# A prologue with two reorderings: the modulation ahead of the low part of Wq, and two signs four slots later

## The chip, the core and the metric

The kernel runs on one core of a Trainium2 chip. Its engines are TensorE (matmuls into the accumulators in PSUM), VectorE (DVE), ScalarE (ACT), GpSimd (POOL) and SyncE (SP, which here issues every transfer). Each engine runs its own list of instructions in order; they wait for one another by semaphores. The time is device microseconds of one execution.

## The reference

One transformer layer with adaptive layer norm, for 16 batches of 256 tokens of width 128, all in float32:

```
mod = silu(c) @ wmod               # per batch: sa, ca, ga, sb, cb, gb
ga, gb: magnitude at least 0.25, sign kept
h = layernorm(x) * (1 + ca) + sa
x = x + ga * (attention(h) @ Wo + bo)      # 16 heads of 64, 4 key/value heads, rotary q and k
h = layernorm(x) * (1 + cb) + sb
x = x + gb * ffn(h)                # gelu(h @ bw1.T + b1) @ bw2.T + b2
bw = mean(|w|) per row * sign(w)   # both weights of the ffn are binarized
```

## The kernel before, in words

Every batch goes through a preparing part (layer norm, transposition, projection to q, k and v, rotation, transposition of q and k per head, the row maxima of the scores) and an attention part (scores, exponentials, product with v, normalisation, output projection). The code runs in steps; in each step the attention of one batch stands beside the preparation of the next. Step -1 is preparation alone, step 0 is the attention of batch 0 with the preparation of batch 1, and so on in a loop; the feed-forward part follows at the end. A step has eight slots, and the list SLOTS gives the order of the units in each: `xT` is the transposition of the normalised tokens, `qkv` a projection with its rotation, `kt` and `qt` transpositions of k and q, `s` the raw scores whose maximum is taken, `mT` the transposition of those maxima, `S` the scores that go into the exponential, `m` a product with v. Each engine walks the same list and does its own part of each unit. A unit of which a step has no use is left out: in step -1 slot 0 has xT0, slot 1 qkv02 and qkv12, slot 2 qkv00 and qkv10, slot 3 kt0, slot 4 kt1, slot 5 statistics, qt0, qkv01 and qt1, slot 6 s0 to s3, qkv11, qt2 and mT0, slot 7 qt3 and the normalisation. Step 0 begins with s4, the first scores (S0), s5, s6, the second scores (S1) and s7, later mT1.

Full float32 precision is put together from rounded parts: a high part that ACT rounds and a low part, the difference, that DVE or POOL subtracts. So Wq and Wkv lie in w_all, their high parts in w_hi (L571, L575) and their low parts in w_lo (L744), and a projection is three products (L944, L945, L946); the first waits for h_lo (L763), the low part of the normalised, modulated tokens. These are made by ACT from xT0 with the modulation (h_t, L586), then h_hi (L589).

Before the steps DVE makes the low parts of Wkv and Wq, then copies the modulation out of PSUM (L747, written by L899 on TensorE), adds 1 to two of its six parts (L750), and clears w_all behind 2 x 512 columns (L753), where the maxima will lie. ACT waits for the end of the shifts before its first step.

The rotation of a projection takes DVE two products (L777, L779), POOL a sum (L523), ACT a rounding (L622, the high part) and POOL a subtraction (L527). In step -1 ACT does that rounding at the end of the slot. ACT also takes the transposed k (L599, L601) and q (L604) out of PSUM, and the transposed maxima (L611), which SP sends to q_him_all (L425). TensorE waits for that transfer ahead of the first scores of a quarter (L998).

The signs of the two weights of the feed-forward part are made once. ACT's signs() (L628, L629) writes them into a tile that step 0's second slot will use for probabilities; it runs in step -1 behind the slot SIGNS_AT, after that slot's roundings. TensorE's signs() (L1036, L1038) transposes them, four blocks each, into o_ps at the end of step -1, after slot 7, and waits for both signs first. At the beginning of step 0 ACT takes the transposed signs out of PSUM (L634, L635), and only then does the first exponentials (L672).

Of the kernel before, what the change touches and what calls it, by code (L numbers as in the profile page):

```python
# [40 lines left out]
INNER = HEADS * DH  # L41
PAIRS = HEADS // 2
QK = HEADS + KV
WIDE = (HEADS + 2 * KV) * DH
# [76 lines left out]
TAIL_AT = {("yT", 0): 7, ("zT", 0): 9}  # L121


SIGNS_AT, SECOND_GATE_AT = 2, 4

SPLIT_PAIRS = (1, 3, 4, 5, 7)

# [135 lines left out]
def adaln_layer(nc, x, wq, wkv, wo, bo, w1, b1, w2, b2, c, wmod, cos, sin, out):  # L263
    ctx = ExitStack()
    with ctx:
# [438 lines left out]
        def _(dve):  # L704
# [34 lines left out]
            dve.tensor_tensor(c_silu[:, :], c_sb[:, :], c_silu[:, :], ALU.mult).then_inc(silu_ready, 1)  # L739
            normalise_tokens(1, 0)  # L740

            for n, cols in enumerate((slice(INNER, WIDE), slice(0, INNER))):
                dve.wait_ge(w_hi_ready, n + 1)
                dve.tensor_tensor(w_lo[:, cols], w_all[:, cols], w_hi[:, cols].bitcast(F32), ALU.subtract).then_inc(w_lo_ready, 1)  # L744

            dve.wait_ge(mod_ps, 1)
            dve.tensor_copy(mod[:, :, :], o_ps[1][:, 0:6 * B].rearrange("p (k b) -> p k b", k=6)).then_inc(mod_raw, 1)  # L747
            dve.wait_ge(mod_raw, 1)
            for k in (1, 4):
                ins = dve.tensor_scalar(mod[:, k, :], mod[:, k, :], 1.0, None, ALU.add)  # L750
            ins.then_inc(mod_shifts, 1)
            dve.wait_ge(w_lo_ready, 1)
            dve.memset(w_all[:, 2 * FF:WIDE], 0.0).then_inc(neg_max_zero, 1)  # L753

# [377 lines left out]
```

## Time and profile before

| | |
|---|---|
| runs | 680.43, 682.64, 682.78 us; median 682.64 |
| profiled execution | 683.84 us, its span 681.8 us |
| TensorE matmul busy | 643.5 us, 94% of the span |
| ScalarE, VectorE, GpSimd busy | 545.9, 454.2, 440.7 us |
| mean granted TensorE clock | 0.985 |

The span is from the first to the last instruction of the profiled execution. Busy times of engines overlap, so that they can't be added; the chain that ended last follows back, from the last instruction, what each instruction waited for, and so shows what sets the time. A row of a timeline gives start, duration, engine, line, operation, what is written from what, a count, and in brackets the idle time ahead and what ended it.

### The profile page before, as it was taken

To read this page: it belongs to the slowest core of one execution; us is meant where nothing else is said; L and a number is where in the kernel's file an instruction comes from. 1 tells how busy PE (TensorE), PEld (TensorE's weight loads), DVE (VectorE), ACT (ScalarE), POOL (GpSimd) and SP (SyncE) were. 2 spreads that over 40 slices of the span, in tenths; PEclk is the share of its full clock that TensorE was granted. 3 is DMA by queue.
4 is the path that set the end of the run, shared out by engine and by line. 5 is a ranking of instruction groups with operands and counts; after the bars stand their busy time and mean duration, and the time that the engine had idled before them with its cause. 6 is when DMAs were issued, how large, how long until landed. Compare 5 with 4: busy or idle time off the path is not lost.

```text
span 681.8 us, 12524 instructions
## 1 busy us (share of the span) xinstructions
PE 643.5 (94%) x3349; PEld 499.2 (73%) x3349; DVE 454.2 (67%) x937; ACT 545.9 (80%) x1147; POOL 440.7 (65%) x397
## 2 busy tenths in 40 slices
PE   4498999999999999999999999999999999988997
PEld 3476777777777777877777777777777877656896
DVE  6474767677676767675767677676767676555672
ACT  3478888788888888888888788888888888767786
POOL 1557676869677676767676869677676767543120
PEclk9698999999999999999999999999999999998999
DMA  8212323333333333323323333333323323322211
GB/s 231 46 33 47 76 53 82 76 79 78 78 78 71 77 72 78 69 57 74 79 51 78 78 79 78 78 78 75 78 67 79 75 61 72 79 64 48 70 40 46
DMA packets 35162, 49.62 MB, mean 73 GB/s; under 512 B 14129, under 2 KB 24385, under 8 KB 35137
## 3 DMA queue, kind: packets, MB, share of 16 engines
q1 hardware_dynamic: 35136, 49.31, 31.6%
q8 instruction: 12, 0.20, 0.1%
q14 instruction: 14, 0.11, 0.0%
HBM read 21.24 MB, written 2.36 MB: 35 GB/s over the span
## 4 chain that ended last, share of the span: by engine, by line
PE 89%; ACT 3%; DMA 2%; issue 2%; DVE 2%; POOL 1%; SPq 0%; DVEq 0%; POOLq 0%; ACTq 0%
PE o_ps L1027 15%; PE o_ps L1017 12%; PE score_ps L998 9%; PE unit_ps L970 9%; PE score_ps L1000 8%; PE unit_ps L959 8%; PE unit_ps L979 8%; PE o_ps L1083 4%; PE unit_ps L944 4%; PE unit_ps L946 3%; PE unit_ps L945 3%; PE unit_ps L974 1%; PE unit_ps L1060 1%; PE unit_ps L1061 1%; DMA w_all<-in_L_attn_Wq 1%
## 5 line engine op out<-in xcount | busy, mean ns | idle before, releaser
L537 POOL TENSOR_TENSOR probs_lo<-probs,probs_hi 128x512 fp32r<-128x512 f32 x160 | 202.5, 1286 | 15.1 <-ACT probs_hi L675 15.1
L523 POOL TENSOR_TENSOR rot_sum<-rot_a,rot_b 128x512 f32<-128x512 f32 (+1 forms) x96 | 105.0, 1100 | 163.9 <-DVE rot_b L779 163.6
L787 DVE TENSOR_REDUCE w_all<-unit_ps 128x2 f32<-128x512 f32 x256 | 167.5, 685 | 56.1 <-PE unit_ps L970 53.7
L672 ACT ACTIVATE probs<-score_ps 128x512 f32<-128x512 f32 x256 | 150.0, 594 | 10.8 <-PE score_ps L1000 9.7
L959 PEld LDWEIGHTS unit_ps<-ident_r,qk_rot 128*128 128x128 f32 x640 | 108.7, 194 | 52.2 <-issue 32.2
L959 PE MATMUL unit_ps<-ident_r,qk_rot 128*128 128x128 f32 x640 | 134.1, 295 | 9.5 <-ACT k_lo L601 6.8
L527 POOL TENSOR_TENSOR qk_rot<-rot_sum,qk_rot 128x512 fp32r<-128x512 f32 (+1 forms) x96 | 116.9, 1231 | 1.5 <-ACT qk_rot L622 1.5
L998 PE MATMUL score_ps<-q_hilo,k_hi 128*128 128x512 f32 x256 | 107.5, 420 | 9.2 <-issue 8.4
L970 PEld LDWEIGHTS unit_ps<-k_hi,q_hilo 128*128 128x128 f32 x512 | 87.4, 191 | 25.4 <-issue 8.5
L1000 PE MATMUL score_ps<-q_him_all,k_lo 65*128 65x512 f32 x256 | 101.4, 396 | 0.0
L970 PE MATMUL unit_ps<-k_hi,q_hilo 128*128 128x256 f32 x512 | 100.0, 298 | 0.2 <-DVE rot_b L779 0.2
L777 DVE TENSOR_TENSOR rot_a<-unit_ps,cos_sb 128x512 f32<-128x512 f32 (+1 forms) x96 | 57.3, 597 | 64.1 <-PE unit_ps L946 63.1
L604 ACT ACTIVATE q_hilo<-unit_ps 128x512 fp32r<-128x512 f32 x128 | 77.0, 601 | 28.6 <-PE unit_ps L959 27.9
L1017 PE MATMUL o_ps<-probs,v_whole 128*65 128x512 f32 x192 | 95.4, 592 | 0.0
L675 ACT ACTIVATE probs_hi<-score_ps 128x512 fp32r<-128x512 f32 x160 | 95.0, 594 | 0.0
L808 DVE TENSOR_TENSOR o_t<-o_un,o_t 128x512 f32<-128x512 f32 x64 | 66.4, 1059 | 34.5 <-DMA o_t<-recip_rows 34.5
L684 ACT ACTIVATE o_un<-o_ps 65x512 f32<-65x512 f32 x128 | 74.9, 585 | 1.7 <-PE o_ps L1027 0.9
L1027 PE MATMUL o_ps<-probs_hi,v_hi 128*65 128x512 f32 x160 | 63.2, 397 | 0.2 <-ACT probs_hi L675 0.2
L998 PEld LDWEIGHTS score_ps<-q_hilo,k_hi 128*128 128x128 f32 x256 | 48.5, 189 | 17.7 <-issue 11.5
L1027 PE MATMUL o_ps<-probs_hi,v_lo 128*65 128x512 f32 x160 | 59.4, 404 | 0.0
L779 DVE TENSOR_TENSOR rot_b<-unit_ps,sin_sb 128x512 f32<-128x512 f32 (+1 forms) x96 | 56.9, 592 | 0.0
L1027 PE MATMUL o_ps<-probs_lo,v_hi 128*65 128x512 f32 x160 | 56.5, 411 | 0.4 <-POOL probs_lo L537 0.4
(107 smaller groups left out, 998.6 us busy)
## 6 DMA issues: line engine op xcount, KB each, us to landing
q_him_all<-q_hilo SPq DMA_DIRECT2D x64, 256.0 KB
o_t<-recip_rows SPq DMA_DIRECT2D x64, 256.0 KB, 3.9
o_un<-o_un SPq DMA_DIRECT2D x32, 256.0 KB, 2.9
out_x<-w_all SPq DMA_DIRECT2D x16, 128.0 KB, 1.8
xa<-in_L_attn_x SPq DMA_DIRECT2D x3, 640.0 KB, 7.5
q_him_all<-neg_max_t SPq DMA_DIRECT2D x64, 4.0 KB
w_all<-in_L_attn_Wq SPq DMA_DIRECT2D x1, 512.0 KB, 5.2
w_sb<-in_L_ffn_w SPq DMA_DIRECT2D x2, 256.0 KB, 3.0
```

Of the source, the lines that this page charges most:

```text
L523: pool.tensor_tensor(total, rot_a[k % 2][:, 0:heads, :], rot_b[k % 2][:, 0:heads, :], ALU.add).then_inc(rot_summed, 1)
L527: pool.tensor_tensor(low, total, high.bitcast(F32), ALU.subtract).then_inc(rot_ready, 1)
L537: pool.tensor_tensor(probs_lo[s % 2][:, jc, :, :], probs[s % 2][:, jc, :, :], probs_hi[s % 2][:, jc, :, :].bitcast(F32), ALU.subtract).the ...
L672: ins = act.activation(probs[s % 2][:, jc, :, :].rearrange("p h i -> p (h i)"), score_ps[jc][:, :], ACT.Exp, scale=SCALE)
L675: ins = act.activation(probs_hi[s % 2][:, jc, :, :].rearrange("p h i -> p (h i)"), score_ps[jc][:, :], ACT.Exp, scale=SCALE)
L787: dve.tensor_reduce(neg_max[u[1] // 4][:, first:first + C], ps[:, :].rearrange("p (c j) -> p c j", c=C), AX.X, ALU.max, negate=True).then_ ...
L959: ins = pe.matmul(ps[:, part * P:(part + 1) * P], qk_rot[:, ch, first + h, :, :].rearrange("p t d -> p (t d)"), ident_r[:, :], start=True, ...
L970: ins = pe.matmul(ps[:, ch * N:(ch + 1) * N], q_hilo[par][:, h, ch * P:(ch + 1) * P], k_hi2[par][:, g, :], start=True, stop=True)
L998: pe.matmul(ps[:, :], k_hi2[par][:, g, js], q_hilo[par][:, hs, :].rearrange("p h i -> p (h i)"), start=True, stop=False)
L1000: pe.matmul(ps[:, :], k_lo1[par][:, g, js], q_him[s // 2 % 2][0:DH + 1, s % 2 * 2:s % 2 * 2 + 2, :].rearrange("p h i -> p (h i)"), start=F ...
L1017: ins = pe.matmul(o_ps[i][0:DH + 1, :], v_whole[par][:, jc, g, :], probs[i][:, jc, :, :].rearrange("p h i -> p (h i)"), start=jc == 0, sto ...
L1027: ins = pe.matmul(o_ps[i][0:DH + 1, :], v[par][:, jc, g, :], p[i][:, jc, :, :].rearrange("p h i -> p (h i)"), start=part == 0, stop=part == 5)
```

## The change

DVE does the low part of Wkv, then the modulation, then the low part of Wq, then the clearing of w_all; before, both low parts stood ahead of the modulation. SIGNS_AT goes from 2 to 6, so ACT's two signs stand behind slot 6 of step -1 and that slot's rounding, and ahead of slot 7. No instruction is added or taken away.

```
--- before.py
+++ after.py
@@ -121,7 +121,7 @@
 TAIL_AT = {("yT", 0): 7, ("zT", 0): 9}
 
 
-SIGNS_AT, SECOND_GATE_AT = 2, 4
+SIGNS_AT, SECOND_GATE_AT = 6, 4
 
 SPLIT_PAIRS = (1, 3, 4, 5, 7)
 
@@ -739,16 +739,18 @@
             dve.tensor_tensor(c_silu[:, :], c_sb[:, :], c_silu[:, :], ALU.mult).then_inc(silu_ready, 1)
             normalise_tokens(1, 0)
 
-            for n, cols in enumerate((slice(INNER, WIDE), slice(0, INNER))):
+            def low_weights(n, cols):
                 dve.wait_ge(w_hi_ready, n + 1)
                 dve.tensor_tensor(w_lo[:, cols], w_all[:, cols], w_hi[:, cols].bitcast(F32), ALU.subtract).then_inc(w_lo_ready, 1)
 
+            low_weights(0, slice(INNER, WIDE))
             dve.wait_ge(mod_ps, 1)
             dve.tensor_copy(mod[:, :, :], o_ps[1][:, 0:6 * B].rearrange("p (k b) -> p k b", k=6)).then_inc(mod_raw, 1)
             dve.wait_ge(mod_raw, 1)
             for k in (1, 4):
                 ins = dve.tensor_scalar(mod[:, k, :], mod[:, k, :], 1.0, None, ALU.add)
             ins.then_inc(mod_shifts, 1)
+            low_weights(1, slice(0, INNER))
             dve.wait_ge(w_lo_ready, 1)
             dve.memset(w_all[:, 2 * FF:WIDE], 0.0).then_inc(neg_max_zero, 1)
```

## Rows read from the trace of the kernel before

**Rows 1.** The chain that ended last, by engine (the page)
```profile
PE 89%; ACT 3%; DMA 2%; issue 2%; DVE 2%; POOL 1%; SPq 0%; DVEq 0%; POOLq 0%; ACTq 0%
```

**Rows 2.** The chain in order of time, start of the span (start us, us, what)
```profile
10.21 0.18 DVE mod L747
...
11.85 0.44 DVE h_lo L763
...
22.82 0.52 ACT probs L628
23.34 0.52 ACT probs L629
...
27.47 0.69 PE unit_ps L959 x2
...
35.84 1.85 DMA q_him_all<-neg_max_t
...
38.30 0.23 PE score_ps L1000
...
40.85 0.30 PE unit_ps L974
```

**Rows 3.** Timeline of TensorE, then VectorE, 7 to 12 us (start, us, engine, line, operation)
```profile
7.09 2.74 PE L899 MATMUL o_ps<-c_t,probs 128*128 128x16 f32 x12 [0.96 <-ACT c_t L573]
...
8.99 1.23 DVE L744 TENSOR_TENSOR w_lo<-w_all,w_hi 128x1024 fp32r<-128x1024 f32 x1 [1.29 <-ACT w_hi L575]
10.13 0.25 DVE L747 COPY mod<-o_ps 128x96 f32<-128x96 f32 x1
10.42 0.25 DVE L750 TENSOR_SCALAR mod<-mod 128x16 f32<-128x16 f32 x2
10.71 0.48 DVE L753 MEMSET w_all<- 128x512 f32 x1
11.85 0.42 DVE L763 TENSOR_TENSOR h_lo<-h_t,h_hi 128x256 fp32r<-128x256 f32 x1 [0.65 <-ACT h_hi L589]
```

**Rows 4.** Timeline of TensorE, then ScalarE, 20 to 28 us
```profile
20.89 1.08 PE L959 MATMUL unit_ps<-ident_r,qk_rot 128*128 128x128 f32 x8 [2.73 <-POOL qk_rot L527]
27.47 0.69 PE L959 MATMUL unit_ps<-ident_r,qk_rot 128*128 128x128 f32 x2 [5.50 <-ACT k_lo L601]
...
23.25 0.61 ACT L629 ACTIVATE probs<-w_sb 128x512 f32<-128x512 f32 x1
```

**Rows 5.** Timeline of TensorE, ScalarE, then VectorE, 34 to 41 us
```profile
34.92 1.09 PE L959 MATMUL unit_ps<-ident_r,qk_rot 128*128 128x128 f32 x4
35.81 0.86 PE L1036 MATMUL o_ps<-ident,probs 128*128 128x128 f32 x4
36.51 0.60 PE L1038 MATMUL o_ps<-ident,probs 128*128 128x128 f32 x4
36.86 0.48 PE L970 MATMUL unit_ps<-k_hi,q_hilo 128*128 128x256 f32 x2
...
37.02 0.63 ACT L622 ACTIVATE qk_rot<-rot_sum 128x512 fp32r<-128x512 f32 x1 [1.21 <-POOL rot_sum L523]
37.56 0.58 ACT L604 ACTIVATE q_hilo<-unit_ps 128x512 fp32r<-128x512 f32 x1
...
37.38 0.69 DVE L787 TENSOR_REDUCE w_all<-unit_ps 128x2 f32<-128x512 f32 x1 [0.31 <-PE unit_ps L970]
38.81 1.89 DVE L787 TENSOR_REDUCE w_all<-unit_ps 128x2 f32<-128x512 f32 x3 [0.74 <-PE unit_ps L970]
```

**Rows 6.** Windows: length, busy by engine (x instructions), then TensorE clock, DMA
```profile
22.00:23.00 1.00, 0.00 (x0) 0.00 (x0) 0.00 (x0) 0.81 (x2) 1.00 (x2) 0.83 0.00 0
27.40:35.80 8.40, 8.12 (x31) 7.35 (x32) 5.25 (x10) 2.58 (x6) 3.33 (x4) 0.50 0.16 32
36.00:37.00 1.00, 1.00 (x10) 1.00 (x9) 1.00 (x1) 0.00 (x0) 0.99 (x1) 0.84 0.00 0
```

**Rows 7.** Timeline of ScalarE near 50 us
```profile
50.23 0.27 ACT L611 ACTIVATE neg_max_t<-unit_ps 8x128 fp32r<-8x128 f32 x1 [1.98 <-PE unit_ps L974]
```

More of the change, by code:

```diff
@@ L121 @@
 TAIL_AT = {("yT", 0): 7, ("zT", 0): 9}
-SIGNS_AT, SECOND_GATE_AT = 2, 4
+SIGNS_AT, SECOND_GATE_AT = 6, 4
 SPLIT_PAIRS = (1, 3, 4, 5, 7)
@@ L740, in _, with low_weights @@
             normalise_tokens(1, 0)
-            for n, cols in enumerate((slice(INNER, WIDE), slice(0, INNER))):
+            def low_weights(n, cols):
                 dve.wait_ge(w_hi_ready, n + 1)
                 dve.tensor_tensor(w_lo[:, cols], w_all[:, cols], w_hi[:, cols].bitcast(F32), ALU.subtract).then_inc(w_lo_ready, 1)
+            low_weights(0, slice(INNER, WIDE))
             dve.wait_ge(mod_ps, 1)
@@ L751, in _ @@
             ins.then_inc(mod_shifts, 1)
+            low_weights(1, slice(0, INNER))
             dve.wait_ge(w_lo_ready, 1)
```

## The prediction

> **What bounds the kernel now.** I read the page's chain first. TensorE holds 89% of it, and the lines of the prologue are hardly there, so a change in the prologue can only shift the start of that long TensorE stretch [rows 1]. The chain in order of time then shows what the first 41 us wait for; there TensorE is mostly the one that waits [rows 2, 3]. Three places in it are touched. The low part of Wq (8.99, 1.23 us) stands ahead of the modulation (10.21), and both stand ahead of h_lo (11.85). The two signs are two pieces of 0.52 us each (22.82 and 23.34) ahead of the k evictions, which release TensorE at 27.47. And the transfer of the first maxima, issued at 35.84, is what TensorE waits for before its first scores; three reductions on DVE later the chain reaches the second maxima transpose at 40.85, and from there the chain stays on TensorE until ACT's step at 50.23 [rows 7]. I take the start of that transpose, 40.85, as the mark: what shifts it shifts the end.
>
> **The modulation ahead of the low part.** DVE has to wait for the six products with wmod, which end at 7.09 + 2.74 = 9.83 [rows 3]. From there, with durations of the rows: copy at 9.87, 0.25; the two shifts 0.04 later, 0.25, so until 10.41. The shifts began at 10.42 and would begin at 10.16, so ACT's h_t and h_hi gain 0.26. But the low part of Wq now follows the shifts on DVE, and behind it stand the clearing of the maxima tile and only then h_lo. That is 10.41 + 1.23 + 0.48 = 12.12 with full durations, and 10.33 + 1.14 + 0.40 = 11.87 if each starts as early as the copy started after the low part (1.14 behind its start, [rows 3]) and the others overlap by the same 0.08. h_lo started at 11.85. So the 0.65 us in which DVE sat idle ahead of h_lo is filled and overrun: the edit costs between 0.02 and 0.39 (0.04 of gap at each of three joints added to the upper sum), and I take 0.20, the middle, since the rows hold joints of both kinds. Below nothing would need the products to end earlier than modelled by more than the overlap; I keep -0.10 as the end. What depends on the low part itself is not reached: it ends near 11.6, ahead of h_lo, and the first projection waits for h_lo. The five gate operations behind h_lo move with it. The whole chain up to the signs is then 0.20 late.
>
> **The signs out of slot 2.** ACT is done with the last rotation's high part and would begin the k evictions where the first sign began, at 22.82 in the chain; the two signs were 2 x 0.52 = 1.04 us of it [rows 2]. Nothing else holds the evictions: the eight transposes for k ended at 20.89 + 1.08 = 21.97 [rows 4]. So the restart of TensorE moves from 27.47 to 27.47 - 1.04 + 0.20 = 26.63, and with it all that hangs on it, 0.84 earlier: the q evictions, the maxima, their transfer to q_him (issued at 35.00, no longer late for the scores), and the last rotation's high part on ACT, 37.02 to 36.18 [rows 5]. SP's queue issues in the same order and only earlier; POOL's subtractions likewise.
>
> **The signs behind slot 6.** On ACT slot 6 ends with that high part, which waits for POOL's sum, so the idle 1.21 us ahead of it is not filled by the signs; they come after it. Start 36.18 + 0.54 (what the high part and the following eviction are apart, 37.02 to 37.56) = 36.72; the second sign starts 0.52 later and takes 0.61 [rows 4], so it ends at 37.85; TensorE follows 0.04 later, as at the other joints. Queued behind them on ACT are the eviction of qt3 (37.76 against 37.56), the two evictions of the transposed signs and the first exponentials. On TensorE the eight sign transposes stand between the preparing step and step 0, in order, and wait for both signs. Before, they ran at 35.81 with the signs long there. Now TensorE has done its last qt3 product at 36.01 - 0.84 = 35.17 and stands until 37.89. Behind the transposes stand s4, the first scores, s5, s6, s7: so this wait takes the place of the one that ended with the transfer.
>
> How long are the transposes? The second four stand 36.86 - 36.51 = 0.35 us ahead of s4, at the higher clock; the first four took 0.70, while the clock rose [rows 5, 6]. Eight are 0.70 us at 2.4 GHz and 1.40 at 1.2 GHz. I take the slower, because the same first four met the lower clock, and because TensorE now idles 2.7 us right ahead of them; I keep the faster as an end. Then s4 starts at 37.89 + 1.40 = 39.29 (38.59 at the faster), where it started at 36.86. DVE's reduction of s4 follows 0.52 later (37.38), four reductions at 1.89 / 3 = 0.63 are 2.52, and the transpose of the maxima follows 0.14 after the last (38.81 + 1.90 to 40.85): 39.29 + 3.18 = 42.47, against 40.85. **Sum: +1.62 us; +0.92 with the faster transposes.** By parts: -1.04 for the signs, +0.20 for the modulation, and +2.46 for what the new wait adds.
>
> The profiled execution is 683.84 us (span 681.8, so 2.04 around it) and would become 685.46. It lies 1.20 above the median of the runs shown, 682.64; I add the difference to the median: **684.3 us**.
>
> **Rivals.** (1) The clock stays low into step 0. For it: the record falls to 0.5 between 22 and 23, shortly after TensorE stopped, and comes back only between 36 and 37 [rows 6], some 8.9 us after TensorE began again at 27.47; in the changed kernel TensorE works only from 26.63 to 35.17 and then stands. Against it: the pause of 2.73 us ahead of 20.89, as long as the new one, did not slow what followed (eight in 1.08 us, while two took 0.69 after the pause of 5.50) [rows 4]. The price: a score product takes 0.23 on the chain [rows 2], and a unit s, two products of half its width, as much; at half the clock 0.46. s4, two score products, s5, s6, two score products and s7 are eight of these, 3.68; the last one's end is 0.25 later (s4's 0.48 less 0.23, [rows 5]), then a reduction 0.63 and 0.14: 4.70 after 39.29 is 43.99, +3.1 us, 685.8. The Trainium skill (TensorE: Matmul & The Clock Gate, section HAM oscillation) tells of a kernel whose short bursts of matmuls, each followed by a wait, come back to the throttled clock and start cold. By that rule this rival holds, 685.8; by the row of the 2.73 us pause the faster end of my sum does, 683.6.
> (2) On the other side: TensorE's pause shrinks from 5.50 us to 4.46 (it begins 0.20 later and ends 0.84 earlier), and the stretch after the restart runs at 2.4 GHz. Its place is what was 27.4 to 35.8. There TensorE is busy 8.12 of 8.40 us at a clock of 0.50 [rows 6]; half of that is 4.06, but DVE's 5.25 busy us and the exchanges with ACT stay as long. I count a third of the 4.06 as saved, 1.35, an estimate. Then the sum is 0.92 - 1.35 = -0.4: 682.2, below today's median. It decides from the point at which that gain exceeds 0.92. For it: the pause of 2.73 us did not slow what followed, and 4.46 lies between that and 5.50 [rows 4]. Against it: the record fell within about a microsecond of 21.97, long before 26.63 [rows 6].
> (3) The change moves what it says but step 0 swallows it: ACT has an idle 1.98 us ahead of 50.23 [rows 7], and the end would stay, 682.6. Against it: that idle time waits for TensorE itself (the third maxima transpose), and TensorE is in the chain there; the idle time moves with it.
>
> **How the numbers follow.** My forecast has 0.55, with 683.3 to 684.6 as its own range; rival 1 has 0.22, rival 2 0.11, rival 3 0.12. The range goes from rival 2's 682.2 to rival 1's 685.8, with 0.6 on either side, a quarter of the 2.35 by which the runs shown differ: 681.6 to 686.4. About 0.5% (3.4 us) is what a measurement of this kernel tells from no change; slower than 686.05 needs rival 1 and a little more, 0.12; faster than 679.2 would need a gain that no case here has, 0.02; within it 0.86.
>
> **What would show it.** In the changed trace: h_t's start before 10.5 and h_lo's start at or after 11.87 (right: the modulation is paid back on DVE; h_lo at 11.6 would be wrong). The k evictions directly behind the last high part, and TensorE's restart near 26.6. On ACT the signs near 36.7; TensorE's transposes released by the second sign, not before 37.5; the first scores no longer released by a DMA. The maxima transpose that stood at 40.85 near 42.5. The prediction is wrong if the transposes are released before 36.8, if TensorE's pace is at the higher clock before 33, or if the mark moves and the span does not.

## The result, and the profile after

The changed kernel takes 684.76 us (median of 20 runs, 682.13 to 687.60) against 682.37 (20 runs, 680.43 to 683.48). The ratio is 1.0038, 95% interval 1.0025 to 1.0052: slower by 2.6 us by the ratio (the two medians are 2.4 apart), with all of the interval above 1, and by less than half a per cent. The forecast was 684.3, 1.7 us above the median then shown; its own range ended at 684.6, and rival 1 stood at 685.8.

The timeline of the changed kernel's ScalarE (ACT) and VectorE (DVE) at the first edit; it answers [rows 3]:

```profile
5.94 0.63 ACT L571 ACTIVATE w_hi<-w_all 128x512 fp32r<-128x512 f32 x1 [3.10 <-DMA w_all<-in_L_attn_Wkv]
...
9.47 0.26 DVE L748 COPY mod<-o_ps 128x96 f32<-128x96 f32 x1 [2.17 <-PE o_ps L901]
9.76 0.25 DVE L751 TENSOR_SCALAR mod<-mod 128x16 f32<-128x16 f32 x2
9.92 1.22 DVE L744 TENSOR_TENSOR w_lo<-w_all,w_hi 128x1024 fp32r<-128x1024 f32 x1
11.20 0.48 DVE L755 MEMSET w_all<- 128x512 f32 x1
11.60 0.36 DVE L765 TENSOR_TENSOR h_lo<-h_t,h_hi 128x256 fp32r<-128x256 f32 x1
```

DVE runs without idle time from the copy to h_lo: the low part of Wq and the clearing now stand between the shifts and h_lo, and the wait of 0.65 us for h_hi is gone. h_lo itself is 0.25 earlier than in [rows 3], 11.60 for 11.85; why is told below.

The timeline of TensorE, ACT and DVE around the signs; it answers [rows 4, 5]:

```profile
26.30 0.69 PE L961 MATMUL unit_ps<-ident_r,qk_rot 128*128 128x128 f32 x2 [3.61 <-ACT k_lo L601]
...
33.75 1.09 PE L961 MATMUL unit_ps<-ident_r,qk_rot 128*128 128x128 f32 x4
37.57 0.66 PE L1038 MATMUL o_ps<-ident,probs 128*128 128x128 f32 x4 [2.73 <-ACT probs L629]
38.07 0.90 PE L1040 MATMUL o_ps<-ident,probs 128*128 128x128 f32 x4
38.62 0.77 PE L972 MATMUL unit_ps<-k_hi,q_hilo 128*128 128x256 f32 x2
...
42.99 0.30 PE L976 MATMUL unit_ps<-ident,w_all 128*128 128x128 f32 x1
...
35.85 0.63 ACT L622 ACTIVATE qk_rot<-rot_sum 128x512 fp32r<-128x512 f32 x1 [1.21 <-POOL rot_sum L523]
36.38 0.61 ACT L628 ACTIVATE probs<-w_sb 128x512 f32<-128x512 f32 x1
36.91 0.61 ACT L629 ACTIVATE probs<-w_sb 128x512 f32<-128x512 f32 x1
37.43 0.57 ACT L604 ACTIVATE q_hilo<-unit_ps 128x512 fp32r<-128x512 f32 x1
...
39.44 0.69 DVE L789 TENSOR_REDUCE w_all<-unit_ps 128x2 f32<-128x512 f32 x1 [3.54 <-PE unit_ps L972]
40.72 2.13 DVE L789 TENSOR_REDUCE w_all<-unit_ps 128x2 f32<-128x512 f32 x3 [0.59 <-PE unit_ps L972]
```

TensorE restarts 1.17 us earlier, finishes its last product for qt3 1.17 earlier, and then stands 2.73 us for the second sign: `[2.73 <-ACT probs L629]`, where no such wait was in [rows 5]. The idle 1.21 us ahead of L622 on ACT is untouched; the signs come behind it. The second maxima transpose, the mark of the prediction, comes at 42.99 instead of 40.85, 2.14 later.

The windows of the same stretch (length; busy by engine; the last three columns are the clock of TensorE, the share of the DMA engines and GB/s):

```profile
36.00:38.00 2.00, 0.43 (x4) 0.43 (x5) 0.00 (x0) 2.00 (x4) 1.27 (x1) 1.00 0.01 2
38.00:40.00 2.00, 2.00 (x11) 1.86 (x9) 0.56 (x1) 0.99 (x2) 0.00 (x0) 0.56 0.46 92
40.00:42.00 2.00, 2.00 (x10) 1.80 (x9) 1.41 (x3) 0.78 (x3) 0.00 (x0) 0.59 0.19 39
```

After the pause the clock falls, at 38.2, in the middle of the transposes, and comes back near 41.6: from s4 to the second scores, most of what the mark waits for, TensorE runs at 1.2 GHz. In [rows 6] it had just risen at this place.

One thing looks wrong at first: the mark is 2.14 later, yet the span of this profiled execution, 681.1, is shorter than that before, 681.8. The transposed maxima on ACT (start, duration, line) show where the shift goes, first in the kernel before, then in the changed one, then in a second trace of the changed one (the first of the two further traces below):

```profile
60.51 0.27 ACT L611 ACTIVATE neg_max_t<-unit_ps 8x128 fp32r<-8x128 f32 x1
69.75 0.25 ACT L611 ACTIVATE neg_max_t<-unit_ps 8x128 fp32r<-8x128 f32 x1
```

```profile
62.74 0.27 ACT L611 ACTIVATE neg_max_t<-unit_ps 8x128 fp32r<-8x128 f32 x1
70.57 0.25 ACT L611 ACTIVATE neg_max_t<-unit_ps 8x128 fp32r<-8x128 f32 x1
```

```profile
63.22 0.27 ACT L611 ACTIVATE neg_max_t<-unit_ps 8x128 fp32r<-8x128 f32 x1
72.50 0.25 ACT L611 ACTIVATE neg_max_t<-unit_ps 8x128 fp32r<-8x128 f32 x1
```

Up to 60 us the whole shift is there, 2.23 and 2.71. Over the next piece the kernel before takes 9.24 us, the changed one 7.83, its second trace 9.28. The windows of this piece say why:

```profile
60.00:64.00 4.00, 3.47 (x11) 2.82 (x12) 0.60 (x1) 2.46 (x6) 0.52 (x1) 0.57 0.02 3
```

```profile
60.00:64.00 4.00, 2.41 (x10) 1.43 (x11) 0.35 (x1) 3.93 (x10) 2.79 (x3) 1.00 0.00 0
```

The trace before (first window) has the clock down for 3.4 us here, the changed one's first trace (second window) has it up, and the second trace has it down again from 63.1 to 66.5. This second fall costs 1.4 us; it stands in the one trace of the kernel before and in two of the three traces of the changed kernel. Like with like, before against the second trace, the shift goes on whole: 2.75 at 72.5, and still 2.72 at the last transposed maxima, 607.46 us in the kernel before. The first trace is 0.86 behind there. Then the kernel before has one more fall, which neither of these two traces of the changed kernel has (windows of the kernel before, then of the second trace):

```profile
624.00:628.00 4.00, 4.00 (x18) 3.35 (x17) 2.70 (x16) 1.23 (x3) 0.84 (x2) 0.65 0.31 66
```

```profile
624.00:628.00 4.00, 2.91 (x19) 2.51 (x18) 2.22 (x12) 3.42 (x9) 1.37 (x2) 1.00 0.09 17
```

Behind it the spans end at 681.8, 681.1 and 682.9: the changed kernel makes up 1.6 us in either trace. So the shift of the mark does reach the end, and two falls, one missing near 62 and one near 625, hide it in the profiled pair. Each is worth about 1.5 us, so two single spans can't be compared to better than that here, and the medians are what counts.

### The profile page after: what moved, and what is told of

The parts are those of the page before. It is cut to its first block, busy times and chain, and to the rows that moved or that the text cites. A ratio compares the mean times of both kernels' runs of the same rounds, so it can differ in the third digit from the quotient of the medians.

```text
span 681.1 us, 12524 instructions
## 1 busy us (share of the span) xinstructions
PE 643.5 (94%) x3349; PEld 499.6 (73%) x3349; DVE 453.2 (67%) x937; ACT 546.1 (80%) x1147; POOL 440.8 (65%) x397
## 4 chain that ended last, share of the span: by engine, by line
PE 87%; ACT 3%; DVE 3%; DMA 3%; issue 2%; POOL 1%; SPq 1%; DVEq 0%; ACTq 0%; POOLq 0%
PE o_ps L1029 15%; PE o_ps L1019 12%; PE score_ps L1000 9%; PE unit_ps L972 9%; PE score_ps L1002 8%; PE unit_ps L961 8%; PE unit_ps L981 8%; PE unit_ps L946 4%; PE unit_ps L948 3%; PE unit_ps L947 3%; PE o_ps L1085 3%; PE unit_ps L976 1%; ACT k_hi L599 1%; DMA recip_rows<-recip 1%; DMA o_t<-recip_rows 1%
## 5 line engine op out<-in xcount | busy, mean ns | idle before, releaser
L604 ACT ACTIVATE q_hilo<-unit_ps 128x512 fp32r<-128x512 f32 x128 | 77.0, 601 | 27.2 <-PE unit_ps L961 26.3
```

## The experiments

What had to be told apart: which of the two edits makes the loss; whether it is the wait of TensorE or the clock that falls in it; and whether another place for the signs keeps the 1 us that leaving slot 2 is worth.

**The modulation alone.** The changed kernel with SIGNS_AT at 2.

```
-SIGNS_AT, SECOND_GATE_AT = 6, 4
+SIGNS_AT, SECOND_GATE_AT = 2, 4
```

> The modulation ahead of the low part of Wq, signs left at slot 2. My theory (h_lo stands behind the low part and the clearing either way): between 0.6 us faster and 0.3 us slower than before, by which of the two weight transfers lands later, so a ratio of 0.999 to 1.0005; h_lo starts 4.9 us after the first product with wmod, as in the changed kernel. Rival (this edit carries part of the loss of 2.4 us): at least 0.8 us slower than before.

Measured: 682.49 us (12 runs) against 682.79, ratio 0.9991, interval 0.9972 to 1.0009. Nothing that can be told from no change, and the rival's 0.8 us (1.0012) lies outside. h_lo started 4.91 us after the first product with wmod (6.55 to 11.46), as expected.

**The signs alone.** The kernel before with SIGNS_AT at 6.

```
-SIGNS_AT, SECOND_GATE_AT = 2, 4
+SIGNS_AT, SECOND_GATE_AT = 6, 4
```

> Signs behind slot 6, modulation in its old place. My theory (the wait for the signs on TensorE is the whole loss): about 2.4 us slower than before, 684.8 for 682.4, with runs spread over 5 us as in the changed kernel; the sign transposes are released by the second sign after an idle time on TensorE of about 2.7 us. Rival (the two edits make the loss together): under 1.2 us slower.

Measured: 685.93 us (683.00 to 688.38) against 682.79, ratio 1.0041, interval 1.0019 to 1.0063. Its TensorE (timeline):

```profile
37.68 0.66 PE L1036 MATMUL o_ps<-ident,probs 128*128 128x128 f32 x4 [2.73 <-ACT probs L629]
...
43.09 0.30 PE L974 MATMUL unit_ps<-ident,w_all 128*128 128x128 f32 x1
```

The same wait, the same mark to 0.1 us, and a loss of the same size. As far as these intervals tell, the signs make all of it; the rival's 1.2 us (1.0018) lies just outside.

**Fillers in the wait.** The changed kernel, with products into the bank that the transposes overwrite:

```
+                for _ in range(6):
+                    pe.matmul(o_ps[0][:, :], w_hi[:, 0:P], w_hi[:, 0:512], start=True, stop=True)
                 pe.wait_ge(signs_ready, 2)
```

> The changed kernel with six additional products of 512 columns into the first product bank on TensorE, ahead of its wait for the signs; their result is overwritten by the transposes. Theory of the clock (half the runs lose 2 to 3 us more because TensorE's clock falls in the idle 2.7 us and stays low into step 0): the fillers hold the clock, the upper half of the runs (685.4 to 687.6) goes, median 683.3, 0.9 us over before. Rival (the spread has another cause, and the wait alone costs 2.4): median 684.5 to 685, spread as in the changed kernel; or, if the fillers are still running when the signs are there, up to 0.5 us above it.

Measured: 683.62 us (682.01 to 686.03) against 682.79, ratio 1.0007, interval 0.9989 to 1.0026. Ten of its twelve runs lie at 684.5 or below, where ten of the twenty of the changed kernel did, and four of the twelve of the kernel with the signs alone. The interval just touches that of the changed kernel (1.0025 to 1.0052), so the times make the gain likely; the trace shows where it comes from. TensorE in it (timeline):

```profile
34.23 1.59 PE L1037 MATMUL o_ps<-w_hi 128*128 128x512 f32 x6
37.42 0.66 PE L1040 MATMUL o_ps<-ident,probs 128*128 128x128 f32 x4 [1.59 <-ACT probs L629]
37.92 0.60 PE L1042 MATMUL o_ps<-ident,probs 128*128 128x128 f32 x4
38.27 0.48 PE L972 MATMUL unit_ps<-k_hi,q_hilo 128*128 128x256 f32 x2
...
41.53 0.30 PE L976 MATMUL unit_ps<-ident,w_all 128*128 128x128 f32 x1
```

The signs are still waited for, and the transposes start within 0.15 us of where they did without fillers. But the record stays at 1.00 to 42 us, the transposes take 0.85 us instead of 1.05, and from s4 to the mark it is 3.26 us instead of 4.37. The mark is at 41.53: 0.68 behind the kernel before, 1.46 ahead of the changed one. Of these 1.46, 0.15 is the earlier start of the transposes and 1.31 is the clock: about three fifths of the 2.14 at the mark. The other two fifths are the wait, less what leaving slot 2 gave.

**Transposes behind slot 0.** The changed kernel; TensorE's transposes and ACT's evictions of them both moved from the joint between the steps to behind slot 0 of step 0:

```
-                    if st.number == -1 and s == PAIRS - 1:
+                    if st.number == 0 and s == 0:
                         signs()                       # TensorE
...
-                if st.number == 0:
-                    signs_transposed()
...
+                    if st.number == 0 and s == 0:
+                        signs_transposed()            # ScalarE
```

> The changed kernel, signs still behind slot 6, but TensorE transposes them only behind slot 0 of step 0, and ACT takes them out of PSUM there. Theory (the loss is made where TensorE waits for the signs ahead of step 0): nothing waits for the signs, the first scores start near 36.8 on their transfer, the second maxima transpose near 40 to 40.5 instead of 43.0, and the time is 0.3 to 1.0 us below the kernel before. Rival (ACT's two signs ahead of the eviction of qt3 are what delays step 0, wherever the transposes stand): the second maxima transpose stays above 42 and the time 2 us above before.

Measured: 684.93 us against 683.30, ratio 1.0023, interval 1.0005 to 1.0042. This theory fell. TensorE (timeline):

```profile
36.39 0.47 PE L1000 MATMUL score_ps<-q_hilo,k_hi 128*128 128x512 f32 x1 [1.44 <-DMA q_him_all<-neg_max_t]
...
37.89 0.77 PE L972 MATMUL unit_ps<-k_hi,q_hilo 128*128 128x256 f32 x2 [0.55 <-ACT q_hilo L604]
...
40.15 1.06 PE L1038 MATMUL o_ps<-ident,probs 128*128 128x128 f32 x4
...
43.25 0.43 PE L976 MATMUL unit_ps<-ident,w_all 128*128 128x128 f32 x1
```

The first scores did start on their transfer, at 36.39, and nothing waits for the signs any more. But TensorE has two other pauses instead, 1.44 for the transfer and 0.55 for the eviction of qt3, which stands behind the signs on ACT; the clock falls near 37.4 and stays down for 6.8 us, and the eight transposes, 1.57 us at that clock, now stand in the middle of step 0's work. The mark is at 43.25, where the rival had it. Signs ahead of slot 7 cost on ACT too, and the clock has to be looked after wherever the pause is put. How much each of the two took here was not separated.

**Signs behind slot 5.** The kernel before with SIGNS_AT at 5.

```
-SIGNS_AT, SECOND_GATE_AT = 2, 4
+SIGNS_AT, SECOND_GATE_AT = 5, 4
```

> Signs behind slot 5, where ACT sat idle 2.17 us ahead of the eviction of qt2, modulation in its old place. My theory (leaving slot 2 is worth 1.04 us; what costs is that the transposes wait): the transposes don't wait, 0.8 to 1.3 us faster than before, 681.3, and the spread of the runs no larger than before's 3 us. Rival (what is gained ahead of the scores is lost to the transfer or to DVE): same as before within 0.3 us. Second rival (any later place of the signs costs): slower by 1 us or more.

Measured: 682.58 us against 682.79, ratio 0.9995, interval 0.9975 to 1.0015. The time doesn't settle it: 0.3 us better, and anything from 1.7 better to 1.0 worse would fit. The trace is clear (timeline of ACT, then TensorE):

```profile
31.86 0.62 ACT L628 ACTIVATE probs<-w_sb 128x512 f32<-128x512 f32 x1
32.38 0.61 ACT L629 ACTIVATE probs<-w_sb 128x512 f32<-128x512 f32 x1
33.99 0.60 ACT L604 ACTIVATE q_hilo<-unit_ps 128x512 fp32r<-128x512 f32 x1 [1.00 <-PE unit_ps L959]
...
34.32 0.62 PE L1036 MATMUL o_ps<-ident,probs 128*128 128x128 f32 x4
...
36.75 0.47 PE L998 MATMUL score_ps<-q_hilo,k_hi 128*128 128x512 f32 x1 [1.13 <-DMA q_him_all<-neg_max_t]
...
39.77 0.30 PE L974 MATMUL unit_ps<-ident,w_all 128*128 128x128 f32 x1
```

The signs fill idle time of ACT (1.00 us is still left of 2.17), the transposes wait for nothing, the first scores wait for their transfer as in [rows 2], and the mark is 1.08 ahead of the kernel before, 39.77 for 40.85, still 1.09 ahead at 59.4. That is the 1.04 us of the two signs, kept.

**Fillers in the whole prologue.** The kernel with the signs behind slot 5, and TensorE filled: 16 transposes of the identity at its start, and products with w_hi into the first product bank, 4 ahead of the first projection, 6 ahead of kt0, 10 ahead of qt0.

```
...
+                if st.number == -1 and part == 0 and u in (("qkv", 0, 2), ("kt", 0), ("qt", 0)):
+                    if u[0] == "qkv":
+                        pe.wait_ge(w_hi_ready, 1)
+                    warm({"qkv": 4, "kt": 6, "qt": 10}[u[0]])
```

> Signs behind slot 5, modulation in its old place, and TensorE filled where it idles in the prologue: 16 transposes of the identity before the first one, 4 products of 512 columns ahead of the first projection, 6 ahead of kt0, 10 ahead of qt0, all into the first product bank, their results overwritten. Theory of the clock: the stretch from the first projection to the first scores runs at 2.4 GHz, the second maxima transpose comes 1.5 to 3 us before that of the signs-at-slot-5 kernel, 39.77, and the time is 2 to 4 us below the kernel before, 679 to 680.5. Rival (DVE, ACT and POOL set the pace of this stretch and the fillers get into the way): within 0.7 us of the signs-at-slot-5 kernel.

Measured: 681.79 us against 683.30, ratio 0.9977, interval 0.9953 to 1.0001; its mark at 38.37. The gain of 1.6 us is below the 2 to 4 expected, and the interval just touches 1.

> The kernel before with the same fillers, signs at slot 2. Theory of the clock: 1 to 3 us below the kernel before; the restart of TensorE stays at its wait for the k evictions, near 27.2, and what follows is faster. The fillers end 5.5 us into a longer pause, so that the clock may fall again: then 0.5 us. Rival (no gain from the clock): within 0.4 us of before.

The same fillers with the signs at slot 2: 683.84 against 683.30, ratio 1.0004, interval 0.9984 to 1.0023. By the time the rival is right: no gain. Its mark is 1.15 ahead of before (39.70), and 0.9 still stands at 85 us, but by 98 it is 0.5 behind; the trace shows TensorE idle 1.5 us near 90 with no releaser. The filled kernel with the signs behind slot 5 loses its lead in its trace too: 2.48 at 60 us, 1.56 at 98, 0.06 at 114, with pauses of TensorE of 1.04 us near 89 (no releaser) and 1.23 us at 109 (ahead of first scores that wait for the maxima's transfer). Why stays open, and so does how much of a lead made in the prologue reaches the end.

**All three together.** Signs behind slot 5, the fillers, and DVE's order as in the changed kernel.

> Signs behind slot 5 with the fillers, and the modulation ahead of the low part as in the changed kernel. Theory: the modulation's order is worth nothing measurable, so the time is that of the filled kernel without it within its interval, 0.9953 to 1.0001 of before, 681.0 to 682.5. Rival (the earlier h_t adds its 0.3 us, and the fillers carry it on): 0.996 or less.

Measured: 681.45 us against 682.83, ratio 0.9972, interval 0.9953 to 0.9990: faster than the kernel before by 1.9 us by the ratio (the medians are 1.4 apart) and, by the two ratios, than the changed one by 4.5. Against the filled kernel without the modulation (0.9977) no difference can be told; the rival's 0.996 is inside the interval and not shown. The fillers don't hold the clock to the end. In this trace TensorE still waits 2.11 us for the k evictions, the restart runs fast, and the windows have the clock falling near 27.5:

```profile
22.00:26.00 4.00, 1.89 (x10) 1.29 (x9) 0.00 (x0) 3.47 (x7) 1.86 (x2) 1.00 0.00 0
26.00:30.00 4.00, 3.24 (x18) 2.96 (x18) 2.25 (x4) 1.54 (x3) 1.28 (x1) 0.69 0.17 35
30.00:34.00 4.00, 4.00 (x19) 3.71 (x18) 3.92 (x7) 1.96 (x5) 2.97 (x3) 0.50 0.18 37
```

**Two more traces of the changed kernel.** Its 20 runs have a gap between 684.16 and 685.36, ten on either side.

> The changed kernel once more, for a second trace of it: its runs fall into two groups, 682.1 to 684.2 and 685.4 to 687.6. Theory of the clock: the trace has a record of 0.5 that begins between 34 and 41, at the wait for the signs, lasts 3.4 us or more, and the longer the stretch at 0.5 the later the second maxima transpose (42.5 to 44.5). Rival (the groups come from elsewhere): the second maxima transpose stands within 0.3 us of 43.0 and the difference lies after 100 us.

> As the look before it: a third trace of the changed kernel, with the same two expectations.

Measured: 684.92 and 686.39 us, marks at 43.46 and 43.48, clock down from 35.8 and 35.6 for 6.8 us. The windows of the first:

```profile
36.00:38.00 2.00, 0.80 (x4) 0.80 (x5) 0.00 (x0) 1.63 (x4) 1.26 (x1) 0.50 0.00 0
38.00:40.00 2.00, 2.00 (x10) 1.90 (x9) 0.36 (x1) 0.79 (x2) 0.00 (x0) 0.50 0.63 127
40.00:42.00 2.00, 2.00 (x9) 1.71 (x8) 1.41 (x3) 0.89 (x2) 0.00 (x0) 0.50 0.02 4
```

And its TensorE (timeline):

```profile
37.20 1.11 PE L1038 MATMUL o_ps<-ident,probs 128*128 128x128 f32 x4 [3.48 <-ACT probs L629]
38.11 1.06 PE L1040 MATMUL o_ps<-ident,probs 128*128 128x128 f32 x4
38.82 0.77 PE L972 MATMUL unit_ps<-k_hi,q_hilo 128*128 128x256 f32 x2
...
43.46 0.30 PE L976 MATMUL unit_ps<-ident,w_all 128*128 128x128 f32 x1
```

The theory has the record right, a longer stretch at 0.5 and a later mark. But the mark is only 0.5 later than in the first trace, not the 2 to 3 us that part the groups; the larger part is the fall near 63 shown above: 1.93 us apart at 72.5, of which 1.45 arose after 63.2. So the split is not made at the wait alone. Nor does the mean granted clock put the twenty runs in order: two of the slower ten (685.36 and 685.52) show 1.000, one of the faster ten (683.99) 0.984. What sets whether the second fall comes was not tried, and what parts the groups stays open.

## Why the prediction held, and which steps did not

**The modulation: size right, place wrong.** The mechanism was right: DVE, not ACT, releases h_lo, and the 0.26 us that h_t gains is spent there. In the seven traces with the new order h_lo stands 5.66 to 5.73 us behind the start of the rounding of Wkv, and in the five with the old order 3.95 or 3.96 behind that of Wq. With the roundings begun as in the trace before (6.34 and 7.90) h_lo would stand at 12.00 with the new order and at 11.85 with the old, a cost of 0.15; the forecast had 0.20. But h_lo was forecast at 11.87 or later and came at 11.60, since the new order hangs on Wkv's transfer and no longer on Wq's, and Wkv's rounding began at 5.94 instead of 6.34. The forecast held the landings fixed and did not see that the edit changes which transfer sets h_lo.

**Leaving slot 2: right.** From the first projection to the restart it is 15.32 us in the modulation-only kernel and 14.28 in the signs-only one: 1.04, the two signs of [rows 2].

**The new wait: right.** The signs came behind the idle 1.21 us and not into it, the second sign releases the transposes after 2.73 us of idle TensorE (2.72 by the forecast's numbers, 35.17 to 37.89), and the transfer no longer releases the first scores.

**The clock: the step that failed.** The forecast took the transposes at the lower clock, 1.40 us, and all behind them at the higher, 3.18 us to the mark. In the first trace they took 1.05, and the rest 4.37; in the two further traces they took 1.62, more than even the slower term, and the rest 4.64 and 4.62. That is the mechanism of rival 1, priced there at 4.70. The shift of the mark, 2.14 to 2.63, lies between the forecast's 1.62 and the rival's 3.1, and so does the time. That it came out so near the forecast is in part luck: at the mark of the first trace a rest 1.19 longer is met by transposes 0.35 shorter that began 0.32 earlier, at 37.57 for 37.89. With the clock held by fillers the mark moved 0.68, and the faster end of the sum was 0.92.

The argument for the wrong choice was the pause of 2.73 us in [rows 4], after which the eight transposes still ran fast. That row shows only the 1.08 us behind the pause. The record of that trace falls near 22.7 [rows 6], 0.7 us after those transposes ended, so it does not show that the pause left the clock alone; in the changed kernel's first trace, too, the first four transposes still ran fast, 0.50 us as with the fillers, and the fall came behind them. The Trainium skill (TensorE: Matmul & The Clock Gate, section HAM oscillation) speaks of bursts with waits between them that come back cold, and these traces bear it out: after 3.48 us of waiting for ACT the transposes start at the lower clock, and after 2.73 us the clock falls 0.65 us behind the restart.

**Rivals 2 and 3.** The shorter pause did not keep the clock up: the products after the restart at 26.3 stand 0.43 us apart in the changed kernel as before. In its first trace that is no test, since the products ahead of the pause stand 0.43 apart too. In the two further traces they stand 0.23 apart ahead of it; the pause is 4.46 us, as rival 2 had it, and the products behind it stand 0.43 apart. The clock comes back there near 32.4, before the 33 that the prediction named as a sign of being wrong; TensorE is done with qt3 earlier, at 33.72, and only waits longer for the signs, 3.48 us. Step 0 swallows nothing: 2.14 at the mark, 2.23 at 62.7. The prediction had named a moved mark with an unmoved span as what would prove it wrong. That happened in the one profiled pair, by falls of the clock elsewhere, and it was a bad test: a span is only worth as much as the clock record beside it.

## What to carry to other kernels

A piece of work that is moved off one engine's path lands in front of something on another: ask what waits for its result, and in whose queue. When two engines prepare for a third, put the piece into the idle time itself (here ACT's wait ahead of qt2, which undid the loss; a gain over the kernel before is not shown by the times), not behind the instruction that ends it. And price a new pause of TensorE with what follows it at half the clock, not with the pause alone: here 1.31 of the 2.14 us at the mark were the clock, and six throw-away products in the pause won that part back in the trace that has them.

## What the runs showed that was not expected

The record of the clock begins with its first change; the windows print 1.00 ahead of that. In the changed kernel's trace they give 1.00 from the start to 38.0, while the three products of a projection stand 0.43 us apart up to 33, twice the 0.23 us of the higher clock. The pace of equal matmuls is the surer reading there.

Wkv's rounding began at 6.31 to 6.34 us in three traces (the kernel before, signs at 6 alone, signs at 5) and at 5.58 to 5.98 in the nine others, though its transfer is issued at 2.17 in the traces before and after alike. Which of the edits does that, and how, stays open.
